# The first norm of the next chunk's rows moves from a chunk's last unit into its first

**Profiler page.** The page is one execution under the profiler, slowest core; times in us unless marked ns, Lnnn a source line. Parts: engine busy times, 40 slices in busy tenths (PEclk is TensorE's granted clock), DMA queues, the critical chain, the costliest instruction groups (busy, mean ns, idle before and its releaser), DMA issues.

```text
span 1986.4 us, 46968 instructions
## 1 busy us (share of the span) xinstructions
PE 1707.7 (86%) x14448; PEld 1252.4 (63%) x14448; DVE 1844.9 (93%) x3078; ACT 1580.7 (80%) x4189; POOL 1570.9 (79%) x1282
## 2 busy tenths in 40 slices
PE   4888888888899889988899889988899988888995
PEld 3556655655666666665666666665666666665894
DVE  4899999997999999998999999998899999997776
ACT  5888888878888888878888888878788888884454
POOL 1898999885788888876788888876788888884574
PEclk8999999989999999989999999989899999998998
DMA  2000000000000000000000000000000000005113
GB/s 55 1 1 0 0 0 0 0 0 1 1 0 0 0 0 0 0 0 1 2 0 0 0 0 0 0 0 1 1 0 0 0 0 0 0 0 180 37 51 93
DMA packets 25810, 21.25 MB, mean 11 GB/s; under 512 B 6166, under 2 KB 22316, under 8 KB 25740
## 3 DMA queue, kind: packets, MB, share of 16 engines
q1 hardware_dynamic: 22988, 14.74, 2.5%
q0 software_dynamic: 2752, 5.64, 1.1%
HBM read 15.46 MB, written 4.92 MB: 10 GB/s over the span
## 4 chain that ended last, share of the span: by engine, by line
PE 37%; DVE 14%; ACT 11%; issue 8%; POOL 6%; DVEq 1%; DMA 0%; POOLq 0%; SPq 0%; ACTq 0%
PE ups L1469 13%; DVE hring L958 7%; POOL gring L403 6%; PE yps L1446 6%; PE mm L1409 4%; ACT U L482 3%; PE ups L1823 3%; ACT nrm L558 2%; ACT decay L540 2%; PE mm L1401 2%; DVE hring L968 2%; PE ups L1475 1%; PE mm L1839 1%; DVE xD L852 1%; PE mm L1426 1%
## 5 line engine op out<-in xcount | busy, mean ns | idle before, releaser
L403 POOL TENSOR_TENSOR gring<-hring,crep 128x1024 f32<-128x1024 f32 x576 | 1363.8, 2368 | 232.5 <-DVE hring L968 149.7
L482 ACT ACTIVATE U<-v,Bn 128x256 f32<-128x256 f32 x2176 | 896.4, 498 | 0.0
L958 DVE TENSOR_TENSOR_SCAN hring<-decay,hcar,ups 128x512 f32<-128x512 f32 x663 | 793.2, 1256 | 16.0 <-PE ups L1469 16.0
L1469 PE MATMUL ups<-ident,U 128*128 128x128 f32 x4608 | 731.2, 285 | 17.5 <-ACT U L482 5.5
L1469 PEld LDWEIGHTS ups<-ident,U 128*128 128x128 f32 x4608 | 553.7, 150 | 228.5 <-issue 153.5
L968 DVE TENSOR_TENSOR_SCAN hring<-decay,hcar,ups 128x256 f32<-128x256 f32 x978 | 661.8, 724 | 31.5 <-PE ups L1469 15.6
L1446 PE MATMUL yps<-gring,sel 128*32 128x256 f32 x4608 | 373.6, 397 | 116.8 <-POOL gring L403 114.2
L1446 PEld LDWEIGHTS yps<-gring,sel 128*32 128x32 f32 x4608 | 91.7, 109 | 220.1 <-POOL gring L403 175.6
L1409 PE MATMUL mm<-imix,yT 128*128 128x256 f32 x544 | 129.0, 380 | 0.0
L1475 PEld LDWEIGHTS ups<-ident,hcaT 72*128 72x128 f32 x816 | 126.0, 195 | 0.0
L1475 PE MATMUL ups<-ident,hcaT 72*128 (+1 forms) x816 | 116.3, 212 | 0.0
(11 more groups left out here) (262 smaller groups left out, 2103.0 us busy)
## 6 DMA issues: line engine op xcount, KB each, us to landing
decay<-in_We SPq DMA_DIRECT2D x12, 384.0 KB, 7.2
decay<-in_We SPq DMA_DIRECT2D x12, 192.0 KB, 6.8
gring<-y_rows SPq DMA_DIRECT2D x8, 256.0 KB, 4.9
xmid<-in_hidden SPq DMA_DIRECT2D x8, 128.0 KB, 3.2
h_rows<-U SPq DMA_DIRECT2D x4, 256.0 KB, 3.7
out<-xmid SPq DMA_DIRECT2D x8, 128.0 KB, 1.9
U<-h_rows,nx POOLq DMA_INDIRECT x43, 2.8
y_rows<-U,nx POOLq DMA_INDIRECT x43, 2.4
```

The source lines that it names most:

```text
L403: nc.gpsimd.tensor_tensor(gring[:, g % 4, :, :], hring[:, g % 4, :, :], crep[:, b, q:q + 1, :].to_broadcast([128, 4, T]), ALU.mult).then_i ...
L482: last = A(U[:, q, tt, :, 32 * n:32 * n + 32], v[:, b, tt, :].rearrange("p (k d) -> p k d", k=8), ACT.Copy, scale=Bn[:, b, tt, 4 * q + n:4 ...
L958: V.tensor_tensor_scan(hring[:, g % 4, 2 * k:2 * k + 2, :].rearrange("p j t -> p (j t)"), decay[:, tile // 2, b, :, :].rearrange("p j t -> ...
L1469: last = MM(ups[:, bank, at:at + 128], U[:, q, tt, 4 * blk + j, :], ident[:, :], start=True, stop=not state, is_transpose=True, skip_group ...
```

**Timings so far.**

- median of 3 runs: 1988.94 us (1985.5 to 1990.69)
- profiled execution, its own time: 1988.17 us
- span of the profile: 1986.4 us
- VectorE (DVE) busy: 1844.9 us, 93%
- TensorE (PE) busy: 1707.7 us, 86%
- ScalarE (ACT) busy: 1580.7 us, 80%
- GpSimd (POOL) busy: 1570.9 us, 79%
- mean granted clock of TensorE: 0.973
- first unit of the second chunk: VectorE's idle time before tile 4, and before tile 16, both ended by a decay: 1.19 us, 1.08 us
- last unit of the second chunk: TensorE's idle time before 877.22 us, ended by GpSimd: 0.90 us

**Computes.**

```python
def fp_step(y_prev):                       # run 8 times damped, then once more
    x_tilde = (x - y_prev) @ W_mix.T + y_prev
    bc = _shift1(y_prev) @ W_bc.T
    Bt = bc_normalize(B0 + bc[..., :16])
    Ct = bc_normalize(C0 + bc[..., 16:])
    y = _selective_scan(x_tilde, delta, A, Bt, Ct, D)
    return layer_norm(y)
...
h = _layernorm(x, axis=-1) * (1 + ca) + sa     # the first norm, rows of 128
x = x + ga * mixer(h)                          # xz = h @ W_in.T, x_dbl = x @ W_x.T, delta = softplus(...)
h = _layernorm(x, axis=-1) * (1 + cb) + sb
x = x + gb * ffn(h)
```

**Change tried.** For each chunk with a next one, the statistics of the next chunk's rows (`ln1_stats`) are put behind tile 3 of the chunk's first unit on VectorE, the normalisation (`ln1_norm`) behind tile 19 of the same unit, and the square root between them (`norm_in`) behind the decays on ScalarE. In the chunk's last unit the modulation (`ln1_mod`) moves from place 5 to place 1, and TensorE's transposes of the normalised rows (`h_in`) from slot (0, 2) to slot (0, 0), between the unit's first two input steps.

```diff
@@ ScalarE @@
             def chunk(c, more):
                 for n in range(8, 16):
                     decays(c, n)
+                if more:
+                    norm_in(c + 1)
 
                 act.wait_ge(v_ok, c * UC + 1)
...
                 w = c * UC + UC - 2
-                if more:
-                    norm_in(c + 1)
-
                 slot(w + 1, 1, EV - 1, last=True, nxt=False, midway=(lambda: x_out_T(c + 1)) if more else None,
@@ VectorE @@
                 scans(c * UC, 0, 0, True, first=c * 16,
                       after=([(3, lambda: gate(c - 1)), (7, lambda: residual(c - 1, True))] if c else []) +
-                      mixed(c * UC + 1, 1, c * (UC - 1) + 1, 3) + [(22, states)])
+                      ([(3, lambda: ln1_stats(c + 1, True))] if more else []) +
+                      mixed(c * UC + 1, 1, c * (UC - 1) + 1, 3) + [(22, states)] +
+                      ([(19, lambda: ln1_norm(c + 1, True))] if more else []))
...
                 w = c * UC + UC - 2
-                if more:
-                    ln1_stats(c + 1, True)
                 after = chain(w, 0, last=True)
                 if more:
-                    after = [(1, lambda: ln1_norm(c + 1, True)), (5, lambda: ln1_mod(c + 1))] + after
+                    after = [(1, lambda: ln1_mod(c + 1))] + after
                 scans(w + 1, 1, EV - 1, True, after=after, pairs=pairs)
@@ TensorE @@
-                    after = {(0, 2): [h_first], P_BACK: [back_last], P_FORTH: [forth_after], (4, 1): [x_after],
+                    after = {(0, 0): [h_first], P_BACK: [back_last], P_FORTH: [forth_after], (4, 1): [x_after],
                              (5, 2): [lambda: delta_low(n)], (6, 2): [lambda: delta_up(n)]}
```

**Outcome.** Run time went down by 0.59%.

The changed kernel takes 1975.71 us (median of 5 runs, 1974.50 to 1977.05) against 1988.94 us. By the medians it is 13.2 us faster. The ratio of the two is estimated at 0.9941 (11.7 us), with a 95% interval of 0.993 to 0.9953, which is 9 to 14 us. The profiled execution took 1974.5 us, its span is 1972.7 us.

A forecast was written before the change was run, and what follows sets the result against it. VectorE was taken to bound a chunk's last unit but not its first. Three borders of 4.05 us less about 0.25 us give 11.4 us: 1988.94 to 1977.5 us, 8 times in 10 between 1972.5 and 1983.

The forecast's parts named there:

- VectorE's work leaves a stretch that VectorE bounds: Chunk's last unit, VectorE: 1.17 us for statistics and reciprocal and 1.12 us for the four normalised tiles are saved a border.
- VectorE's stalls of 1.25 us before a scan and 0.51 us before the statistics of y go: Last unit: VectorE's losses to the inputs (1.25 us) and transposes of y (0.51 us), behind TensorE's late transposes, disappear.
- The transposes get a place in an idle 0.90 us at the unit's start.: Last unit, TensorE: with tiles made long before, the transposes (1.08 us) run in an idle 0.90 us at its start.
- The first unit absorbs the moved work for 0 to 0.5 us.: Chunk's first unit: VectorE idles 1.19 us before tile 4 and 2.08 us after L859; moved work costs 0 to 0.5 us.
- the normalisation was put at 1.3 us: First unit, VectorE: normalisation with its reciprocal takes 1.3 us, within the idle 2.08 us after L859.
- ScalarE's table load (1.28 us) and root moved forward as forecast: First unit, ScalarE: after the decays (about 498.1), table load and 0.2 us root end at 499.6, before the needed 500.46.
- The last quarter of U: First unit, L682: it ends 1.5 us later, at 502.9, still in time for VectorE's tile 24.
- The strongest way to the other side: Nothing of 3.8 us moved work absorbed, transposes hold scans 1.08 us: 4.9 us a border against 4.05, 1991.4 us; slower 0.03.
- The sum: Whole kernel: three borders of 4.05 us less about 0.25 us give 11.4 us gain.

**Why the prediction was right, and where a step of it was wrong.**

The main cause of the 13.2 us (1988.94 to 1975.71): at each of the three borders between chunks the next chunk's norm stood in a stretch that VectorE bounds, and while it was made TensorE waited 2.75 to 2.89 us for it, and ran at half clock for 10 us. Of the gain in these stretches 7.05 us is VectorE's work that left them, 4.44 us is TensorE's clock, and 0.84 us the wait and the order. The distance from the statistics of y in the unit before the last to those in the last unit of a chunk was 26.69, 27.93 and 27.92 us and is 22.91, 23.65 and 23.65 us, 12.33 us less in sum. The runs split this into three steps along one chain of kernels (each step is priced with the others as they stand in its row; another order of steps was not run):

| step | distances | sum of the gain |
|---|---|---|
| the kernel before | 26.69, 27.93, 27.92 | |
| TensorE's wait filled with 16 transposes, so that its clock stays full | 25.51, 26.30, 26.29 | 4.44 us |
| the changed kernel with VectorE's work done a second time at its old places, where nothing waits for it | 25.26, 26.00, 26.00 | 0.84 us |
| the changed kernel: VectorE's work out of the unit | 22.91, 23.65, 23.65 | 7.05 us |

*VectorE's work leaves a stretch that VectorE bounds: forecast 1.17 + 1.12 = 2.29 us a border.* Right. With this work done once more at its old places the stretch grew by 2.35 us at every border, and the kernel took 1985.11 us instead of 1975.71.

*VectorE's stalls of 1.25 us before a scan and 0.51 us before the statistics of y go, since the transposes no longer stand late and ahead of the next inputs and sums: forecast 1.76 us a border.* The size was right (4.11 measured in all less 2.35 is 1.76), since it was read off the trace as idle time that would go whatever made it; the cause was not, and this is the step that failed. With 16 needless transposes in TensorE's wait, the real ones starting as late as before, 1.48 us a border went, and the kernel before fell from 1988.14 us (the median of its 19 executions beside that run) to 1983.79 us. Order and wait alone were worth 0.28 us. The four transposes of the tiles take 1.08 us in the kernel before and 0.60 us in the changed one, and TensorE's granted clock over the ten us from 880 was 0.51 before and is 1.00 in the matching stretch. The clock fell while TensorE stood idle for 2.75 us: it was 0.91 over the two us from 878, which lie inside that wait, and 0.50 over the nine from 880. The Trainium skill, page "TensorE: Matmul & The Clock Gate", section "What's actually happening", says that the array runs at one of two rates, set by how busy the engine has recently been; the traces agree with it (0.50 over those nine us, 1.00 before and behind them, and 1.00 in the run that only kept the engine at work).

*The transposes get a place in an idle 0.90 us at the unit's start.* They do, but it is worth nothing: with transposes and modulation left at their old places and only the norm moved, the kernel took 1975.65 us, and the distances were the same to 0.01 us. That part of the diff has no effect that the runs can show.

*The first unit absorbs the moved work for 0 to 0.5 us.* Right as far as could be measured: with the moved work left out altogether the kernel took 1975.71 us, the same as with it, and the trace shows 0.2 and 0.6 us for the second and third chunk. Equal medians alone would not show so small a cost, as elsewhere the two traces differ by 3.2 us in places that hold none of this work. One term inside was mis-sized: the normalisation was put at 1.3 us and took 0.17 + 2.51 us. The idle 2.08 us that it stands in covers most of that, and the next scan came 0.48 us late. The first tile waited for GpSimd, as shown further down. ScalarE's table load (1.28 us) and root moved forward as forecast and delayed no scan in the rows: the root ended at 493.71, before the reciprocal at 494.38. The last quarter of U, forecast 1.5 us later, ended 2.68 us after the start of the step that makes bcs, instead of 1.12, and the scan of tile 24 at 500.94 waited for nothing.

*The strongest way to the other side, moved work that isn't absorbed and transposes that hold the scans, 1991.4 us.* Neither happened: leaving the moved work out gained nothing, and putting the transposes back changed nothing.

The sum: 11.4 us forecast, 13.2 measured by the two medians (11.7 by the estimated ratio of 0.9941, and 12.4 against the 19 later executions of the kernel before), of which 12.33 lie in the three stretches against 12.15 forecast there (3 x 4.05). The rest is in the units behind and in the starts of chunks, where TensorE's clock falls for short stretches at varying places. At the end of the first unit of the second chunk after the change four transposes and eight sums took 1.06 and 1.08 us, where others like them take 0.60 and 0.64. The largest such piece is the start of the last chunk, 54.22 us before and 52.40 after: before, the granted clock was 0.50 over the ten us from 1402. With only the norm moved it was again low for ten us (0.51), and the distance 54.27. So these 1.8 us come and go between profiles of kernels with the norm moved, and are not counted as the change's.

**What to carry to other kernels.**

When TensorE waits for a step of another engine, look at the durations of its next matmuls beside the same ones elsewhere, and at the granted clock of that stretch: a wait of 2.75 us was followed by 10 us at half clock, and the clock cost (1.48 us a border) was five times what the order and the wait cost (0.28 us). Not every such wait brings the clock down: in the first unit of the second chunk TensorE waited 2.48 us before 509.24 in the kernel before, and the clock was 1.00 from 505 to 515 us; the changed kernel had a wait of 2.47 us at the same place, before 503.68, and 0.83 from 501 to 511 us. Work without a dependence on the loop (here a norm of rows loaded at the start) belongs where its engine waits for another anyway; moved into such waits, 2.3 us of VectorE work cost some tenths of a microsecond a chunk in the traces. Separate a change's parts on the chip: the part of this one that moves transposes and modulation could have been left out.

**What the runs showed of the hardware that I had not expected.**

The same four `TENSOR_SCALAR nx<-xmid` on VectorE take 1.12 us in the last unit of the kernel before and 2.51 us in the first unit of the changed one. There the first of the four takes 1.74 us, and ends at 496.32, 0.08 us after GpSimd's multiply (496.24). VectorE narrowed to the first of the four, and GpSimd, in the kernel after:

```profile
494.58 1.74 DVE L992 TENSOR_SCALAR nx<-xmid,mv,rs 128x128 f32<-128x128 f32 x1
```

```profile
493.87 2.37 POOL L403 TENSOR_TENSOR gring<-hring,crep 128x1024 f32<-128x1024 f32 x1 [0.85 <-DVE hring L967]
496.17 0.19 POOL L406 COPY hcar<-hring 128x4 f32<-128x4 f32 x1
```

The Trainium skill, page "SBUF — State Buffer", section "Who interferes with whom", says that `tensor_scalar`, where its operands allow it, can enter a mode that needs a port pair shared with GpSimd, and that the one that issues second waits until the first has finished. The rows agree: GpSimd had started 0.71 us earlier, and its own 2.37 us are no longer than usual (2368 ns in the mean).

The traces also have the same pair with other starts. In the kernel before, GpSimd's multiply at the second border is this one:

```profile
877.26 2.35 POOL L403 TENSOR_TENSOR gring<-hring,crep 128x1024 f32<-128x1024 f32 x1
```

There the first tile starts at 879.35, only 0.26 us before the multiply ends, takes 0.35 us, and ends 0.09 us after it. In the changed kernel the first tile at the three places takes 1.98, 1.74 and 1.74 us and ends 0.14, 0.08 and 0.09 us after the multiply. So the tile's end follows GpSimd's end over starts from 0.26 to 1.84 us ahead of it, and that it waits for GpSimd is shown; that a shared port is the reason is argued.

Needless transposes made a kernel faster: 16 of them, 1.97 us of TensorE work a border, took 4.4 us off 1988.14, since they held the granted clock at 1.00 over the ten us behind them (it was 0.51 there without them).
